# A cross-attention and ternary feed-forward kernel: the context's scales in four sets instead of five, and another order of the opening

## The edit

Context tiles 2 to 7 get their scales in two sets (2 to 4 and 5 to 7) instead of three (2 and 3, 4 and 5, 6 and 7). The last set's sums are made in unit 3 instead of in units 2 and 4. The loads of tiles 4 to 7 are issued in other places, and ScalarE squares tile 4 before unit 0's queries. In VectorE's list for the opening units, the sums of weights and context and the low part of the attention's output come before `split_ctx` and `norm_lat`. In GpSimd's list, the low part of the probabilities comes before the query's power. In the prologue, VectorE has another order of the same operations.

```diff
-CTX_SETS = ((0, 1), (1, 2), (2, 4), (4, 6), (6, 8))
-CTX_UNITS = (2, 4)
-K_EPS = [(0, 0, 1), (0, 1, 2), (0, 2, 4), (0, 4, 6), (1, 0, 6), (0, 6, 8), (1, 6, 8)] + [(g, 0, TILES) for g in range(2, GROUPS)]
-O_INV = [(0, 0, 4), (0, 4, 6), (0, 6, 8)] + [(g, 0, TILES) for g in range(1, GROUPS)]
+CTX_SETS = ((0, 1), (1, 2), (2, 5), (5, 8))
+CTX_UNITS = (3,)
+K_EPS = [(0, 0, 1), (0, 1, 2), (0, 2, 5), (0, 5, 8), (1, 0, 8)] + [(g, 0, TILES) for g in range(2, GROUPS)]
+O_INV = [(0, 0, 5), (0, 5, 8)] + [(g, 0, TILES) for g in range(1, GROUPS)]
...
             for i in range(5, NP):
                 load_w(0, i)
+            load_ctx(4)
...
-                if n in (0, 2):
-                    load_ctx(n + 4)
-                    load_ctx(n + 5)
+                if n in (0, 1):
+                    for t in ((5, 6), (7,))[n]:
+                        load_ctx(t)
...
+                if 2 <= n < OPENING:
+                    low_p(n - 2)
                 if n < UNITS:
                     q_power(n)
                 if tile_at(n + 3) is not None:
                     ln_power(tile_at(n + 3), tile_at(n + 3) % 2)
-                if n >= 2:
+                if n >= OPENING:
                     low_p(n - 2)
...
             c_squares(3)
+            c_squares(4)
             squares_q(0)
...
-                if n + 1 in CTX_UNITS:
-                    for t in range(*CTX_SETS[CTX_UNITS.index(n + 1) + 3]):
-                        c_squares(t)
+                for t in {1: (5,), 2: (6, 7)}.get(n, ()):
+                    c_squares(t)
...
+            c_sums(0)
             dve.tensor_tensor(xs[:, 0, 1, :], xn[:, 0, :], xs[:, 0, 0, :], ALU.subtract).then_inc(lat_lo_done, 1)
             w_norms(0, 0)
             w_scales(0, 0)
-            c_sums(0)
-            w_epsilons(0, 0)
             c_norms(0)
             c_scales(0)
-            lat_stats(1)
+            w_epsilons(0, 0)
             split_w(0, 0)
             split_w(0, 1)
             split_ctx(0)
-            norm_lat(1)
+            lat_stats(1)
             w_sums(0, 1)
             c_sums(1)
             c_rows(0)
+            norm_lat(1)
...
-            k_epsilons(0, 2, 4)
+            k_epsilons(0, 2, 5)
...
-                    o_scales(0, 0, 4)
+                    o_scales(0, 0, 5)
                 if g and part == 0:
                     q_epsilons(g)
-                    k_epsilons(g, 0, 6 if g == 1 else TILES)
+                if g > 1:
+                    k_epsilons(g, 0, TILES)
...
             for n in range(1, OPENING):
                 norm_q(n - 1)
-                if tile_at(n + 1) is not None:
-                    split_ctx(tile_at(n + 1))
-                if tile_at(n + 2) is not None:
-                    norm_lat(tile_at(n + 2))
-                if chain_in(n):
+                if n > 1 and chain_in(n):
                     w_sums(*chain_in(n))
                 if n in CTX_UNITS:
                     c_sums(CTX_UNITS.index(n) + 3)
                 if n >= 4:
                     low_ot(n - 4)
+                if tile_at(n + 1) is not None:
+                    split_ctx(tile_at(n + 1))
+                if tile_at(n + 2) is not None:
+                    norm_lat(tile_at(n + 2))
+                if n == 1:
+                    w_sums(*chain_in(n))
                 if n >= 2:
                     row_max(n - 2)
...
                     k_epsilons(0, a, b)
-                    if a == 6:
-                        k_epsilons(1, a, b)
+                    k_epsilons(1, 0, TILES)
```

## The computation

```python
# x (16, 64, 512) latents, ctx (16, 64, 512) context; 32 heads, 8 kv heads, head size 128
x = x + xattn(layernorm(x), ctx, Wq, Wk, Wv, Wo, q_norm_w, k_norm_w)
x = x + ffn(layernorm(x), w_gate, w_up, w_down)

def xattn(latents, context, ...):
    kv = concatenate([context, latents], axis=1)
    q, k, v = latents @ Wq, kv @ Wk, kv @ Wv          # split into heads
    q, k = rms_norm(q, q_norm_w), rms_norm(k, k_norm_w)
    probs = softmax(q @ k.T / sqrt(128))
    return (probs @ v) @ Wo

def ffn(x, w_gate, w_up, w_down):                     # activations to 8 bits, weights to -1, 0, 1
    return bitlinear(silu(bitlinear(x, w_gate)) * bitlinear(x, w_up), w_down)
```

## Where the time went without the edit

| | before |
|---|---|
| median of 3 runs | 696.99 us (696.44 to 697.85) |
| the profiled execution | 696.87 us, span 695.1 us |
| TensorE busy, share of the span | 667.7 us, 96% |
| VectorE busy | 583.9 us, 84% |
| ScalarE busy | 487.0 us, 70% |
| GpSimd busy | 399.4 us, 57% |
| mean granted clock of TensorE | 0.984 |

### Its profile

The page is one execution under the profiler, slowest core; times in us unless marked ns, Lnnn a source line. Parts: engine busy times, 40 slices in busy tenths (PEclk is TensorE's granted clock), DMA queues, the critical chain, the costliest instruction groups (busy, mean ns, idle before and its releaser), DMA issues.

```text
span 695.1 us, 15055 instructions
## 1 busy us (share of the span) xinstructions
PE 667.7 (96%) x4737; PEld 433.0 (62%) x4742; DVE 583.9 (84%) x1355; ACT 487.0 (70%) x1841; POOL 399.4 (57%) x533
## 2 busy tenths in 40 slices
PE   6978999999999999999999999999999999989896
PEld 5654666666666666666666666666666666655553
DVE  5999988688868886888779988999899987887885
ACT  6766768677876687678767786678776665675753
POOL 3765776555655665556555666666656666632440
PEclk7997999999999999999999999999999999999999
DMA  9596568657875798668655886588755565432334
GB/s 307 138 203 117 119 138 152 122 112 166 176 139 116 144 192 158 112 136 196 117 112 120 168 176 131 108 175 179 140 100 107 118 124 71 69 62 44 80 89 118
DMA packets 213632, 93.06 MB, mean 134 GB/s; under 512 B 196016, under 2 KB 196144, under 8 KB 213552
## 3 DMA queue, kind: packets, MB, share of 16 engines
q1 hardware_dynamic: 213552, 92.09, 64.9%
HBM read 42.60 MB, written 2.10 MB: 64 GB/s over the span
## 4 chain that ended last, share of the span: by engine, by line
PE 78%; DVE 11%; DMA 3%; issue 3%; ACT 2%; POOL 2%; SPq 1%; DVEq 0%; ACTq 0%; POOLq 0%
PE b_o L1401 7%; PE b_o L1403 7%; PE b_o L1402 7%; PE b_up L1401 4%; PE b_kv L1402 4%; PE b_kv L1401 4%; PE b_kv L1403 4%; PE b_up L1402 4%; PE b_up L1403 4%; PE b_q L1403 3%; PE b_q L1402 3%; PE b_q L1401 3%; PE b_pt L1401 3%; PE b_pt L1403 3%; PE b_pt L1402 3%
## 5 line engine op out<-in xcount | busy, mean ns | idle before, releaser
L711 ACT ACTIVATE prob<-b_s,s_neg,wstat 128x128 f32<-128x128 f32 x256 | 113.8, 454 | 76.9 <-DVE s_neg L1005 76.9
L1401 PE MATMUL b_o<-ws,ot 128*128 128x512 f16 x256 | 98.0, 383 | 2.3 <-DVE ot L1030 2.3
L1402 PE MATMUL b_o<-ws,ot 128*128 128x512 f16 x256 | 98.0, 383 | 0.0
L1403 PE MATMUL b_o<-ws,ot 128*128 128x512 f16 x256 | 98.0, 383 | 0.0
L585 POOL TENSOR_TENSOR qs<-qn,qs 128x512 f16<-128x512 f32 x64 | 75.4, 1179 | 38.6 <-DVE qs L999 38.6
L580 POOL TENSOR_TENSOR ks<-kn,ks 128x256 f16<-128x256 f32 x64 | 43.0, 671 | 70.2 <-DVE ks L1018 70.2
L590 POOL TENSOR_TENSOR ps<-prob,ps 128x512 f16<-128x512 f32 x64 | 74.3, 1161 | 9.0 <-DVE ps L1043 9.0
L1401 PE MATMUL b_up<-ws,kvt 128*128 128x256 f16 x256 | 71.4, 279 | 1.4 <-DVE kvt L893 1.4
L575 POOL TENSOR_TENSOR q_r<-q_v,half 128x4 f32<-128x4 f32 x64 | 69.6, 1087 | 5.0
L1402 PE MATMUL b_up<-ws,kvt 128*128 128x256 f16 x256 | 71.4, 279 | 0.0
L1403 PE MATMUL b_up<-ws,kvt 128*128 128x256 f16 x256 | 71.3, 278 | 0.0
(11 more groups left out here) (196 smaller groups left out, 2037.9 us busy)
## 6 DMA issues: line engine op xcount, KB each, us to landing
f_raw<-w_ffn SPq DMA_DIRECT2D x48, 352.0 KB, 3.4
w_raw<-w_attn SPq DMA_DIRECT2D x32, 336.0 KB, 3.8
w_raw<-w_attn SPq DMA_DIRECT2D x16, 352.0 KB, 3.9
w_raw<-w_attn SPq DMA_DIRECT2D x16, 256.0 KB, 3.2
acc<-x SPq DMA_DIRECT2D x8, 256.0 KB, 3.2
ctx_raw<-ctx_t SPq DMA_DIRECT2D x8, 256.0 KB, 3.6
qt<-qs SPq DMA_TRANSPOSE x128, 2.7
y<-res SPq DMA_DIRECT2D x8, 256.0 KB, 2.7
```

The lines of the kernel that those rows point to most:

```text
L711: e = act.activation(prob[:, i, :], b_s[:, i * P:(i + 1) * P], ACT.Exp, bias=s_neg[:, i:i + 1], scale=s_scale, accum_out=p_sum[:, i:i + 1])
L1401: pe.matmul(dst, hi, rhi, start=first, stop=False)
L1402: pe.matmul(dst, hi, rlo, start=False, stop=False)
L1403: return pe.matmul(dst, lo, rhi, start=False, stop=last)
```

## A guess before measuring

The prediction took VectorE, with short TensorE waits, to bound the opening, and TensorE from about 70 us on. Gains of 1.2 and 1.3 us, minus 0.2 us, made 2.3 us: 694.7 us, range 691.6 to 697.8 us.

## Timing with the edit

Change in run time: -0.22%.

| | before | after |
|---|---|---|
| median | 697.02 us (696.10 to 698.12, 13 runs) | 695.49 us (695.09 to 696.07, 13 runs) |
| ratio, 95% interval | | 0.9978 (0.9970 to 0.9985) |
| the profiled execution | 696.87 us, span 695.1 us | 696.07 us, span 694.3 us |
| TensorE busy | 667.7 us | 663.5 us |
| VectorE busy | 583.9 us | 584.4 us |

The kernel became 1.5 us faster. VectorE runs nine instructions fewer (1346 instead of 1355) and yet is busy 0.5 us longer.

The account below looks back on a forecast made before the run.

Parts of the forecast that it names:

- VectorE sets the pace of the opening, and time won there is kept: First 100 us or so: VectorE, busy 9.08 of 10 us between 60 and 70 us, sets the pace; later units start sooner.
- One set of context scales less saves 1.2 us: VectorE in the opening: some eight to nine small overlapping operations fewer, counted as 1.2 us won.
- The sums ahead of the splits, and the clock, give 1.3 us: Units 3 and 4: sums 2.1 us sooner end TensorE's waits; unit 0's output product at full clock, half counted, 1.3 us.
- GpSimd's new order delays the query's power by under 1 us in some units, mostly hidden, 0.2 us in all: GpSimd, some units: the query's power comes under 1 us later, mostly hidden, counted as minus 0.2 us.
- The rival, in which the clock's drop moves behind 70 us: After 70 us, TensorE-bound: a 10 us window at 0.66 costs 3.4 us, giving about 699.2 us; chance of slower 0.14.

## Looking back

### Why the prediction was right in its direction and near in its sum, and wrong in its parts

Predicted were 694.7 us and a gain of 2.3 us, measured 695.49 us and a gain of 1.5 us. The main cause of the outcome: VectorE's new order in the opening is worth 3.3 us by itself (693.65 us, ratio 0.9953), and GpSimd's new order, with the low part of the probabilities ahead of the query's power (which VectorE's query norm waits for), costs about the same again (putting it back made the changed kernel 3.2 us faster, 692.89 us, ratio 0.9932). The effects don't add up exactly: taken out of the changed kernel, VectorE's order costs 2.1 us (697.68 us, ratio 1.0008). What is left is about what the new order of the prologue gives alone, 1.05 us (696.49 us, ratio 0.9985).

- **VectorE sets the pace of the opening, and time won there is kept.** Right in the main. The lead over the kernel before at unit 11, measured by the start of VectorE's query norm, is the same to within 0.1 us at unit 63, the last of the attention: 1.12 and 1.22 us in the changed kernel, 2.68 and 2.69 us with VectorE's order alone, 4.38 and 4.38 us with GpSimd's order put back. One reading was too broad: TensorE was busy without a gap from 70 to 80 us in the kernel before, but 9.64 us of 10 from 80 to 90 and 8.79 from 100 to 110.
- **One set of context scales less saves 1.2 us.** Not borne out, though not excluded. With VectorE's order alone and five sets, the stretch from unit 0 to 11 took 104.48 us; with four sets and the new prologue as well, 104.66 us. By the ratios, order and prologue alone (0.9953 and 0.9985) make 0.9938, and both with four sets, and with the loads and squares of the context in their new places, measured 0.9932: a difference of 0.4 us, inside the intervals. Neither the four sets nor the new places were run by themselves. The operations did go; VectorE ran nine instructions fewer.
- **The sums ahead of the splits, and the clock, give 1.3 us.** Mechanism seen, size too small by more than half against the order alone. With it the weights' sum of unit 3 came 2.0 us sooner, TensorE's waits of 2.7 and 2.4 us for the sums of units 3 and 4 were gone, and the kernel won 3.3 us. The prediction said that at full clock the output product of unit 0 would take half the time, and counted half of that; it took 5.3 us in the kernel before and 2.8 us with the order alone. The granted clock between 60 and 70 us, which had been 0.66, was 1.00 there, but only 0.85 after the whole change, where the product still took 4.4 us. How much of the 3.3 us is the clock wasn't isolated. The kernel before speaks against clock and time going together one for one: of its 29 executions on one chip, the 15 with a mean granted clock of 0.990 or less had a median of 697.54 us and the 14 with a higher one 697.48 us. What the prediction didn't have is that the order also moved the low part of the attention's output ahead of the split, and took 1.5 us off VectorE's busy time with the same instructions. The largest term is the small scale of the scores' maximum, 4.3 us before and 2.3 us with the order alone, which in two units was no longer held by a GpSimd subtraction.
- **GpSimd's new order delays the query's power by under 1 us in some units, mostly hidden, 0.2 us in all.** This step failed; the order costs 3.2 us. It missed two things. In units 8 and 9 VectorE waits 1.64 and 1.20 us for that power, where in the kernel before it waited at most 0.52. And wherever there are weights to split, GpSimd's subtraction for the low part of the probabilities now starts about 0.17 us after VectorE begins to split them: eleven splits take 13.0 us, and 9.4 with the old order. With the low part ahead in the first of these units only (2 to 4), the splits lost 1.8 us and the stretch up to unit 5 only 0.7 us, so the slower splits aren't paid in full. How the 3.2 us divide between the two stays open.
- **The prologue** had no term at all in the prediction, and its new order gives 1.05 us by itself. The trace of the kernel before showed why it could: VectorE was idle for 1.17 us until x had landed, with splits behind it that were ready.
- **The rival, in which the clock's drop moves behind 70 us,** did not happen: the granted clock is 1.00 in every window of 10 us from 70 to 130 us after the change.

So a missing gain in the prologue, a gain from the order that was put too small, and a cost that was put at nearly nothing made up for one another. That the predicted time was near is mostly luck.

### What to carry to other kernels

When a change reorders several engines at once, a small net effect may be the difference of two large ones: read the start of one operation that recurs in every unit, and undo each engine's order by itself. Here the change without GpSimd's new order was worth 4.7 us (ratio 0.9932), and with it 1.5 us. And before an operation is moved ahead on GpSimd, look at what VectorE does at the moment its input becomes ready: a wait that goes away on TensorE (3.5 us to 0.2 us, for the transposed probabilities) need not be a gain where VectorE is the bound.

### What was not expected of the hardware

A tiny VectorE instruction can be held for as long as a whole GpSimd one. In the kernel before, the 128x4 scale of the scores' maximum (`s_neg`) took 1.22 and 1.21 us at two places and 0.23 us elsewhere. Both times GpSimd began a 128x512 subtraction at the same moment; VectorE and GpSimd in unit 2:

```profile
39.20 1.22 DVE L1005 TENSOR_SCALAR s_neg<-s_max,wstat 128x4 f32<-128x4 f32 x1
```

```profile
39.23 1.16 POOL L531 TENSOR_TENSOR xs<-xn,xs 128x512 f16<-128x512 f32 x1 [0.62 <-ACT xs L673]
```

The subtraction ends at 40.39 us and the scale at 40.42. The Trainium skill, page "SBUF — State Buffer", section "SBUF: two separate sides", calls the shared pair an exclusive lock, held for the whole instruction, and not a split of bandwidth. The trace agrees. So the cost of this meeting went by the length of the other engine's instruction, not by one's own. It took close timing: here the subtraction's record begins 0.03 us after the scale's, and where it began 0.10 us after it or later, as in four units of the changed kernel, the scale took 0.23 us.
